# Four score blocks of the next group, in place of two, ahead of the down products

### What is the reference?

```python
Q, K, V = heads(xq @ Wq + bq), heads(xk @ Wk + bk), heads(xv @ Wv + bv)
scores = jnp.einsum('bhqd,bhkd->bhqk', Q, K) / math.sqrt(D)
scores = jnp.where(causal & padding_mask, scores, -inf)
w = jax.nn.softmax(scores, axis=-1)
x = x + jnp.tanh(g_xattn[1]) * (einsum('bhqk,bhkd->bhqd', w, V) @ Wo + bo)
...                       # h = layernorm(x)
s = jax.nn.sigmoid(h @ gate_w.T)          # 8 experts in 4 groups, 4 chosen of 2 groups: cw
y = jnp.einsum('eni,eih->enh', jax.nn.silu(g) * u, Wd)      # g = h @ Wg, u = h @ Wu
x = x + jnp.tanh(g_ffn[1]) * (jnp.einsum('enh,ne->nh', y, cw) + shared(h))
```

### What was edited?

`EARLY` goes from two to four. At the end of a trip the two last products of values come first, then blocks 0 to 3, then the down products; the transposes `R1` open the next trip, and the router follows blocks 4 and 5 as before. VectorE finishes the normalised rows between the masking of blocks 1 and 2. ScalarE's order of work stays as it was (its copy of the turned rows stands behind the exponentials of block 2).

```diff
-EARLY = 2
+EARLY = 4
...
     for s in range(EARLY, STEPS):
         if s < BLK and s % 2 == 0:
             d += [("S", s), ("S", s + 1)]
-        if front and s == 3:
+        if front and s == EARLY:
             a += ["R1"]
...
-        d += [("V", 5), ("S", 0), ("S", 1), ("V", 6), ("V", 7)]
+        d += [("V", 5), ("V", 6), ("V", 7)] + [("S", n) for n in range(EARLY)]
...
             def a_c(g, at):
                 for s in range(1, STEPS):
+                    if front(at) and s == EARLY:
+                        turned_rows(at)
...
-                    if front(at) and s == 3:
-                        turned_rows(at)
...
+            def inverse_sum(at, n):
+                dve.wait_ge(exp_ready, at("exp", n + 1))
+                nc.vector.reciprocal(rrc[:, n % RING, :], rsm[:, n % RING, :]).then_inc(rsum, 1)
             def v_c(g, at):
+                for n in range(EARLY - 2):
+                    inverse_sum(at, n)
...
                 if tail(at):
-                    values1(at, 5, d_job(at, "V", 5))
+                    for j in range(5, 2 * NB):
+                        values1(at, j, d_job(at, "V", j))
                     dve.wait_ge(mask_ready, at("mask", 2))
-                    for n in range(EARLY):
+                    for n in range(2):
                         masked_scores(at, n, d_job(at, "S", n))
-                    for j in (2 * NB - 2, 2 * NB - 1):
-                        values1(at, j, d_job(at, "V", j))
                 finish_norm(at, x3, xn["F1"], 6, xn3_ready)
+                if tail(at):
+                    for n in range(2, EARLY):
+                        masked_scores(at, n, d_job(at, "S", n))
...
             def t_c(g, at):
                 for s in range(EARLY, STEPS):
+                    if front(at) and s == EARLY:
+                        turn_rows1(at)
                     if s < BLK and s % 2 == 0:
-                        if s == EARLY:
-                            pe.wait_ge(a_done, at("a_done"))
                         query_scores(s // 2, d_bank(at, d_job(at, "S", s)), d_bank(at, d_job(at, "S", s + 1)))
-                    if front(at) and s == 3:
-                        turn_rows1(at)
-                    if front(at) and s == 4:
+                    if front(at) and s == EARLY + 1:
                         router1(at)
...
-                    even, odd = d_bank(at, d_job(at, "S", 0)), d_bank(at, d_job(at, "S", 1))
-                    pe.wait_ge(a_done, at("a_done", a_job(at, "K", 3) + 1))
-                    query_scores(0, even, odd)
                     for j in (2 * NB - 2, 2 * NB - 1):
                         values(at, d_job(at, "V", j), (wv_hi, wv_lo), j)
+                    for k in range(EARLY // 2):
+                        even, odd = d_bank(at, d_job(at, "S", 2 * k)), d_bank(at, d_job(at, "S", 2 * k + 1))
+                        pe.wait_ge(a_done, at("a_done", a_job(at, "K", 4 * k + 3) + 1))
+                        query_scores(k, even, odd)
                 if front(at):
                     for units in DOWNS:
                         units_down(at, units)
```

More of the change, by code:

```diff
@@ L246, in v1_job @@
 def v1_job(j):
-    return j if j < QM - 2 else j - (QM - 2) + EARLY * (j > 4)
+    return j if j < QM - 2 else j - (QM - 2) + 2 * (j > 4)
 def s1_job(n):
-    return 5 - (QM - 2) + n
+    return 5 - (QM - 2) + n if n < 2 else 2 * NB - (QM - 2) + n
 def a_job(at, *name):
@@ L1301, in v_qb @@
                         dve.wait_ge(mask_ready, at("mask"))
-                        for n in range(EARLY):
+                        for n in range(2):
                             masked_scores(at, n, s1_job(n))
+                for n in range(2, EARLY):
+                    masked_scores(at, n, s1_job(n))
             def masked_scores(at, n, job):
@@ L1363, in v_c @@
                     if s < BLK + 2:
-                        n = s - 2
-                        dve.wait_ge(exp_ready, at("exp", n + 1))
-                        nc.vector.reciprocal(rrc[:, n % RING, :], rsm[:, n % RING, :]).then_inc(rsum, 1)
+                        inverse_sum(at, s - 2)
                     if front(at):
@@ L1830, in t_qb @@
                     values(at, v1_job(j), (wv_hi, wv_lo), j)
+                even, odd = d_bank(at, s1_job(2)), d_bank(at, s1_job(3))
+                pe.wait_ge(a_done, at("a_done", A_JOBS["QB"]))
+                query_scores(1, even, odd)
             def project_pair(at, m, job, lo):
```

### What did one profiled run look like?

How to read it: one execution, slowest core, us unless ns; L and a number is a source line. 1 busy time by engine, 2 the same in 40 slices (tenths; PEclk the granted TensorE clock), 3 DMA queues, 4 the chain that set the end, 5 groups by cost and what they waited for, 6 DMA issues and landing times.

```text
span 2682.4 us, 59039 instructions
## 1 busy us (share of the span) xinstructions
PE 2256.9 (84%) x17770; PEld 1851.9 (69%) x17770; DVE 1764.1 (66%) x4077; ACT 1538.7 (57%) x4488; POOL 1176.4 (44%) x1375
## 2 busy tenths in 40 slices
PE   3688888888888888849995899999999999999995
PEld 2566666666666666638994777777777777777774
DVE  4577677767767777743333677777777777777773
ACT  4455556656665655613333766667666666766660
POOL 4244444444444444422224455544555544545542
PEclk9898999989989988979997899999999999999997
DMA  2643443443434333327872011101111111110121
GB/s 85 170 110 110 111 110 110 110 110 106 108 106 109 107 100 102 102 84 213 230 230 71 21 40 28 39 27 29 38 39 39 35 39 31 36 36 22 35 29 40
DMA packets 326350, 221.13 MB, mean 82 GB/s; under 512 B 31328, under 2 KB 303776, under 8 KB 326304
## 3 DMA queue, kind: packets, MB, share of 16 engines
q1 hardware_dynamic: 311936, 174.14, 24.0%
q0 software_dynamic: 14368, 46.42, 6.4%
HBM read 189.80 MB, written 34.22 MB: 84 GB/s over the span
## 4 chain that ended last, share of the span: by engine, by line
issue 33%; PE 31%; POOL 15%; DVE 11%; ACT 4%; DMA 3%; SPq 1%; POOLq 1%; DVEq 0%; ACTq 0%
POOL xs L821 4%; PE PD L1757 4%; PE PM L1766 4%; PE PA L1913 3%; PE PD L2038 2%; PE PA L2052 2%; POOL rst L760 2%; PE PD L2052 2%; DMA ws<-cw_rows 2%; PE PD L1787 2%; POOL er L909 2%; DVE v_sb L1206 2%; PE PD L1684 2%; DVE xn_F L1164 1%; DVE cmp_b L1470 1%
## 5 line engine op out<-in xcount | busy, mean ns | idle before, releaser
L909 POOL TENSOR_TENSOR er<-er,rrc 128x480 f32<-128x480 f32 x256 | 259.9, 1015 | 451.1 <-DVE rrc L1366 451.1
L1055 ACT ACTIVATE er<-er,nmx 128x120 f32<-128x120 f32 x1024 | 389.2, 385 | 108.6 <-DVE nmx L1314 107.9
L1009 ACT ACTIVATE er<-er,zk 120x128 f32<-120x128 f32 x1024 | 308.6, 387 | 178.1 <-DMA er<-scratch 177.7
L1757 PE MATMUL PD<-pT_hid,v_sb 120*64 120x128 f32 x3840 | 268.9, 285 | 22.5 <-ACT pT_hid L1062 16.3
L1757 PEld LDWEIGHTS PD<-pT_hid,v_sb 120*64 120x64 f32 x3840 | 213.7, 141 | 53.2 <-ACT pT_hid L1062 14.5
L1310 DVE TENSOR_TENSOR er<-PD,mask_sum 128x480 f32<-128x480 f32 x256 | 163.8, 640 | 72.8 <-PE PD L1788 71.3
L1766 PE MATMUL PM<-wout_sb,oT 128*128 128x128 f32 x1024 | 147.2, 291 | 62.6 <-DVE oT L1272 62.0
L1055 ACT ACTIVATION_READ_ACCUMULATOR er<-er,nmx 128x1 f32 x1024 | 195.9, 191 | 0.0
L1263 DVE SCALAR_TENSOR_TENSOR pT_hid<-er,PD 120x512 f32<-120x512 f32 x256 | 164.4, 683 | 39.8 <-PE PD L1777 30.5
L796 POOL TENSOR_TENSOR v_sb<-v_sb,rkh 120x1024 f32<-120x1024 f32 x64 | 122.4, 1944 | 153.7 <-DVE zk L1238 153.7
L1766 PEld LDWEIGHTS PM<-wout_sb,oT 128*128 128x128 f32 x1024 | 126.6, 196 | 78.1 <-DVE oT L1272 70.8
(11 more groups left out here) (316 smaller groups left out, 6324.4 us busy)
## 6 DMA issues: line engine op xcount, KB each, us to landing
er<-scratch SPq DMA_DIRECT2D x256, 240.0 KB, 5.6
ab<-scratch SPq DMA_DIRECT2D x256, 128.0 KB
ws<-w_all POOLq DMA_DIRECT2D x74, 384.0 KB, 3.6
ws<-cw_rows SPq DMA_DIRECT2D x64, 256.0 KB, 4.9
xs_in<-xs SPq DMA_DIRECT2D x75, 128.0 KB, 3.4
ys<-ys_sb SPq DMA_DIRECT2D x74, 128.0 KB, 2.4
x_in<-x_kept SPq DMA_DIRECT2D x17, 256.0 KB, 2.6
x_in<-x SPq DMA_DIRECT2D x16, 256.0 KB
```

Of the source, the lines that this page charges most:

```text
L909: pool.tensor_tensor(blk, blk, rrc[:, n % RING, :].unsqueeze(2).broadcast_to([128, HB, SC]), ALU.mult).then_inc(pnorm, 1)
L1009: last = nc.scalar.activation(row, row, ACT.Tanh, bias=zk[:, head:head + 1])
L1055: last = nc.scalar.activation(row, row, ACT.Exp, bias=nmx[:, n % RING, i:i + 1], scale=-1.0, accum_out=rsm[:, n % RING, i:i + 1])
L1757: last = pe.matmul(dst[64 * (i % 2):64 * (i % 2) + 64, (i // 2) * S:(i // 2 + 1) * S], v_sb[:, b, h * DH:(h + 1) * DH], pT[:, (2 * k + i % ...
```

### How long did it take before?

| | before |
|---|---|
| time, median of 3 | 2678.9 us |
| profiled execution: its own time, and its span | 2684.04 us, 2682.4 us |
| TensorE busy, granted clock over the span | 2256.9 us (84%), 0.925 |
| VectorE busy | 1764.1 us (66%) |
| ScalarE busy | 1538.7 us (57%) |
| GpSimd busy | 1176.4 us (44%) |
| mean of one masking (L1310) and one row maximum (L1314) on VectorE | 640 ns, 653 ns |
| mean of one of a block's four exponentials (L1055) and of its sum, on ScalarE | 385 ns, 191 ns |

### What did the forecast say?

TensorE was taken to bound the kernel at the turn between trips. A shorter stop (1.7 us), kept clock (3.3 us) and head start (0.7 us) made 5.7 us in 15 trips, 86 us: 2593 us, range 2555 to 2650 us.

### Did it help?

New time over old: 0.9845, so faster.

The changed kernel takes 2636.8 us (median of 4 runs, 2633.66 to 2640.53 us) beside 2680.2 us of the kernel before on the same chip; the ratio is 0.9845, with a 95% interval of 0.9814 to 0.9877. It is 1.6% faster. 2593 us had been forecast; the range of 2555 to 2650 us holds the result, but the gain is half of what was forecast.

The account below looks back on a forecast made before the run.

Parts of the forecast that it names:

- The stop ahead of the router: At the turn between trips, TensorE waits 2.5 us for ScalarE's copy of the turned rows; 1.7 us were to go.
- ScalarE's empty stretch: ScalarE's 5.67 us idle for block 2's scores, during the down products; two exponentials were to move into it.
- wait for a bank of the down products: Strongest rival: down products wait for VectorE's masking (2 x 1.29 us), 2718 us; slower by over 1% given 0.04.
- the first gate wants the low part: At the turn, a reason, with the router's want of the copy, for leaving 0.8 us of the 2.5 us wait.
- the price of the clock: Behind the turn's stop, about 3.4 us of full clock lost a trip, of which 3.3 us counted as gained.
- no long stop remains: Condition at the turn under which the clock stays up and the 3.3 us a trip are gained.
- TensorE as the bound of the turn: At the turn from one trip of the last phase to the next, TensorE was said to bound the kernel.
- the head start: Exponentials of the early blocks begin sooner, taking 0.7 us a trip from the short stops after the turn.

### Why the kernel got faster, and by half of what was forecast

**The main cause.** The change shortened the chain at the head of a trip, from the transposes of the turned rows to the first product with the values: 14.33 us before, 11.67 to 11.99 us after, and 10.68 us in the turns without a fall of the clock; the trips followed, from 75.0 to 71.9 and 70.85 us. With TensorE's stop (ahead of the router before, ahead of the first gate after) filled by products that nothing uses, so that the clock stays up through the head in either kernel, the head takes 12.65 us before and 10.68 us after; these 2.0 us are the shorter chain alone. Two things make it. ScalarE's copy of the turned rows no longer waits for block 2's exponential: with two early blocks and the copy moved ahead of that exponential, the head took 11.73 us in the three turns at full clock. The two more early blocks bring the other 1.05 us: VectorE masks blocks 2 and 3 during the down products and no longer ahead of the rows' low part, and the gate starts 4.19 us after the transposes with the change, 4.92 us with the copy's order alone, and 5.97 us before (5.16 us with the stop filled).

**Right.** The stop ahead of the router was the one to go after, its reason was read rightly, the exponentials moved into ScalarE's empty stretch, and no wait for a bank of the down products came up. The waits that the change left were also named: the first gate wants the low part.

**Wrong: the price of the clock.** This is the step that failed. The forecast counted the 3.3 us of full clock that a turn had lost as 3.3 us of time, on the condition that no long stop remains; about 0.8 us of it came (the estimate is below). The condition didn't hold: a stop of 1.36 us stayed, and behind it the clock still fell to 0.50 in 9 of 13 turns. And lost clock isn't lost time: with the stop of the kernel before filled by products, which kept the clock at 0.98 to 1.00 over the head, the head took 12.65 in place of 14.33 us, so the 3.4 us were worth 1.7 us. Part of what TensorE gains at full clock it spends in the wait for ScalarE's copy of turned blocks, which rose from 0.84 to 1.65 us. In the changed kernel 1.7 us of lost clock cost 1.05 us.

**Wrong: TensorE as the bound of the turn.** The stop went from 2.50 to 1.36 us, 1.1 us in place of the 1.7 us forecast. The runs show that a shorter stop brings nothing if it delays the chain: with the low part moved ahead of block 4's masking, the stop shrank to 0.42 us and the clock stayed up over the head, but the trips at full clock took 71.7 to 71.8 us, against 70.85 us with the change, since block 4 and all that follows it came later. At the turn the rows' low part, the gate, its tanh, its two products on VectorE, the masking of block 6 and its exponential follow one another, and TensorE waits for them. In a turn with the stop filled the low part ends 4.1 us after the transposes, the tanh starts at 5.1, the masking at 7.2, the exponential at 8.5, the copy of the turned block at 10.1 and the first product with the values at 10.7 us. With ScalarE's exponentials of blocks 4 and 5 cut to one instruction each and the stop filled, twelve of 13 trips stayed at 70.8 to 70.9 us.

**Wrong: the head start.** The 0.7 us from the short stops that follow did not come from there: the wait ahead of the values was 0.84 us and is 0.88 us, that for the heads' output 1.35 and 1.31 us. What lies behind the head did become 0.5 us shorter, from 60.7 to 60.2 us, with TensorE's waits in it as long as before (2.7 us in all); why is not shown.

Together 5.7 us a trip were forecast and 3.2 us came (74.86 to 71.68 us). In the mean of 13 turns the head went from 14.20 to 11.46 us, 2.74 us. As 2.0 us of that are the shorter head at full clock, some 0.8 us are, by estimate, clock that is no longer lost; another 0.5 us lie behind the head. So the stops and the head start, forecast at 2.4 us together, came to about 2.5 us, and the missing 2.5 us are the clock's.

A low part that ends earlier without pushing back block 4 would shorten the trip further, as far as one turn shows. With VectorE's row maxima of blocks 4 and 5 cut short the low part began 0.44 us earlier; in twelve of 13 turns it then took 1.52 in place of 1.08 us, ended at the same time and changed nothing, but in one it took 0.69 us and ended 0.83 us earlier, the head was 10.17 us and the trip 70.31 us.

### What carries over to other kernels?

Don't price a stretch at half clock at half its length unless TensorE is the bound there: here 3.4 us of lost full clock were worth 1.7 us. Follow the chain through the other engines to the next product that waits, and price the clock by that wait. Where a wait is taken away, look for the input that comes second: here the low part of the same rows left a stop of 1.36 of the 2.50 us. To see what a stop costs through the clock alone, fill it with products of constant operands, and then look at the clock of the whole trip: in the kernel before, the fall only moved to a later place.

### What was not expected of the hardware?

The same stop of 1.36 us ahead of the gate was followed by a fall of the granted clock from 1.00 to 0.50, that is from 2.4 to 1.2 GHz, in 9 of 13 turns and by none in four; a stop of 1.31 us ahead of block 8, at 1753.6 to 1754.9 us, had no fall behind it (1.00 in the windows there). What a fall costs depends on where it comes: 3.4 us at 0.50 cost 1.0 to 1.3 us in the head of the changed kernel, and 0.0 to 0.3 us behind the head in the kernel before with its stop filled. The Trainium skill, TensorE: Matmul & The Clock Gate, section "What's actually happening", names two states of the clock gate ahead of the array, half and full rate; the windows agree, 0.53 and 0.78 being stretches in which it changed.

VectorE's low part, two operands in SBUF, took 0.69 us before and 0.66 us with the copy first, 1.07 us with the change, and 1.44 and 1.52 us when it was started earlier. How long it took goes with what GpSimd did at its start. Where no scaling of a block was running, it took the short time, and the scaling that GpSimd started within it took 1.39 and 1.34 us in place of 0.99 us. Where a scaling was running, the low part ended about 0.55 us after that scaling's end, however early it had started: the scalings ended 0.53, 0.89 and 0.98 us after its start. With the row maxima cut short, the next scaling started 0.01 us ahead of the low part in twelve of 13 turns, and the low part took 1.52 us; in the one turn in which the scaling started 0.02 us behind it, the low part took 0.69 us and the scaling 1.52 us. GpSimd's spans are rough in this profile.

The Trainium skill, SBUF — State Buffer, section "SBUF: two separate sides", says that a VectorE operation with two inputs in SBUF and a GpSimd instruction that reads SBUF take a shared pair of ports by an exclusive lock, so that the one that comes second waits out the other's instruction. These durations agree with that, on either side; no run here took GpSimd's work away to show it by itself.
